# Quantised feed-forward: the steps of a token tile spread over several tiles in flight

**Profiler page.** The page is one execution under the profiler, slowest core; times in us unless marked ns, Lnnn a source line. Parts: engine busy times, 40 slices in busy tenths (PEclk is TensorE's granted clock), DMA queues, the critical chain, the costliest instruction groups (busy, mean ns, idle before and its releaser), DMA issues. The chain is left out here.

```text
span 5259.5 us, 57473 instructions
## 1 busy us (share of the span) xinstructions
PE 4122.2 (78%) x16596; PEld 2422.4 (46%) x16606; DVE 2946.2 (56%) x6449; ACT 2011.3 (38%) x4238; POOL 725.5 (14%) x750
## 2 busy tenths in 40 slices
PE   6556656656566374659999999789998999999999
PEld 3444444444444342326666767533333444444443
DVE  4999999999999935655666656533342000000001
ACT  5454454444444134543444444455552111111112
POOL 1223323222233220000000101011111000000000
PEclk7666766666667577778989898899999999999999
DMA  0000000000000010000000000000002000000000
GB/s 19 6 9 8 8 8 8 8 9 7 8 9 6 6 40 25 0 27 6 1 1 1 1 1 1 21 0 0 0 0 88 0 0 0 0 0 0 0 0 32
DMA packets 41587, 47.74 MB, mean 9 GB/s; under 512 B 5792, under 2 KB 34002, under 8 KB 40353
## 3 DMA queue, kind: packets, MB, share of 16 engines
q1 hardware_dynamic: 39264, 44.31, 2.5%
q0 software_dynamic: 1024, 0.28, 0.2%
q10 hardware_dynamic: 1088, 0.84, 0.1%
HBM read 36.47 MB, written 8.39 MB: 9 GB/s over the span
## 5 line engine op out<-in xcount | busy, mean ns | idle before, releaser
L411 DVE SCALAR_TENSOR_TENSOR all_x<-ffn_bank,ffn_row_scales,all_x 128x512 f32 (+1 forms) x16 | 12.0, 751 | 972.7 <-PE ffn_bank L367 972.7
L346 PE MATMUL ffn_bank<-ffn_hidden_a,ffn_h 128*128 128x512 f32 x1024 | 440.8, 592 | 0.0
L358 PE MATMUL ffn_bank<-ffn_hidden_b,ffn_h 128*128 128x512 f32 x1024 | 440.8, 592 | 0.0
L2406 DVE TENSOR_TENSOR mesa_far_products<-mesa_far_products 128x128 f32<-128x128 f32 (+22 forms) x656 | 427.1, 651 | 3.5
L2398 DVE TENSOR_TENSOR mesa_far_products<-mesa_U 128x1760 f32<-128x1760 f32 (+3 forms) x224 | 403.0, 1799 | 0.0
L358 PEld LDWEIGHTS ffn_bank<-ffn_hidden_b,ffn_h 128*128 128x128 f32 x1024 | 194.6, 190 | 244.9 <-issue 244.9
L346 PEld LDWEIGHTS ffn_bank<-ffn_hidden_a,ffn_h 128*128 128x128 f32 x1024 | 194.6, 190 | 244.9 <-issue 243.0
L1537 DVE TENSOR_REDUCE nsa_top<-nsa_scores 128x4 f32<-128x256 f32 (+2 forms) x384 | 181.8, 529 | 207.7 <-PE nsa_scores L1256 207.7
L1836 PE MATMUL mesa_bank<-mesa_identity,mesa_k_beta 128*128 128x128 f32 x64 | 21.2, 434 | 326.6 <-ACT mesa_solution L1986 326.6
L1895 PE MATMUL mesa_bank<-mesa_identity,mesa_o_normed 128*128 128x128 f32 x64 | 21.9, 446 | 312.3 <-POOL mesa_o_normed L2225 312.3
L2225 POOL TENSOR_TENSOR mesa_weights<-mesa_weights,all_x 128x512 f32<-128x512 f32 x128 | 248.6, 1959 | 107.0 <-ACT mesa_weights L2036 106.9
(11 more groups left out here) (457 smaller groups left out, 8843.1 us busy)
## 6 DMA issues: line engine op xcount, KB each, us to landing
mesa_x_chunk<-in_x SPq DMA_DIRECT2D x32, 128.0 KB, 2.5
mesa_x_residual<-in_x SPq DMA_DIRECT2D x32, 128.0 KB, 2.5
x_out<-mesa_wo_out SPq DMA_DIRECT2D x32, 128.0 KB, 2.2
all_x<-x_out SPq DMA_DIRECT2D x8, 512.0 KB, 7.6
ffn_h<-in_h1T SPq DMA_DIRECT2D x1, 4096.0 KB, 17.4
ffn_h<-in_h2T SPq DMA_DIRECT2D x1, 4096.0 KB, 26.4
x_out<-all_x SPq DMA_DIRECT2D x8, 512.0 KB, 3.1
nsa_mask_float<-in_nsa_mask SPq DMA_DIRECT2D x8, 136.0 KB, 2.0
```

The costliest lines, as they stand in the source:

```text
L346: mm = pe.matmul(ps[4 + m % 2][:], h1[:, c, m * P:(m + 1) * P], ha[:, c, :], start=c == 0, stop=c == CI - 1)
L358: mm = pe.matmul(ps[4 + m % 2][:], h2[:, c, m * P:(m + 1) * P], hb[:, c, :], start=c == 0, stop=c == CI - 1)
L2406: a = step(dve.tensor_tensor(far_p[:, 0:half * size, :], far_p[:, 0:half * size, :], far_p[:, (left - half) * size:left * size, :], ALU.add))
```

**Starting point.**

| what | value |
|---|---|
| median of three runs | 5267.89 us (5256.97 to 5268.83) |
| the profiled execution's own time | 5261.26 us |
| its span in the profile | 5259.5 us |
| mean granted clock of TensorE | 0.833 of full |
| busy over the span | PE 78%, DVE 56%, ACT 38%, POOL 14% |
| where the quantised feed-forward lies | weights landed at 1998.3 us, last add ends at 2314.1 us |

**Computes.**

```python
def _weight_quant(w):
    scale = 1.0 / jnp.clip(jnp.mean(jnp.abs(w)), 1e-05)
    wq = jnp.clip(jnp.round(w * scale), -1.0, 1.0) / scale
    return w + jax.lax.stop_gradient(wq - w)

def _act_quant(x):
    scale = 127.0 / jnp.clip(jnp.max(jnp.abs(x), axis=-1, keepdims=True), 1e-05)
    xq = jnp.clip(jnp.round(x * scale), -128.0, 127.0) / scale
    return x + jax.lax.stop_gradient(xq - x)

def _bitlinear(x, w):
    return jnp.einsum('bsi,oi->bso', _act_quant(x), _weight_quant(w))

gate = jax.nn.silu(_bitlinear(x, w_gate))
up = _bitlinear(x, w_up)
return _bitlinear(gate * up, w_down)          # then x = layernorm(x + this)
```

**Change tried.** The list of each engine per step now holds pieces of tiles k-2 to k+4, in another order, and pieces that lie outside the 32 tiles are left out at the ends. `h` has two buffers, `h_scales` four. The copies of the input tile move from ScalarE to GpSimd. The scales are made by two instructions in place of three, and the factors that scale back follow in pieces of their own (`back_x`, `back_h`). The sums of the weights' magnitudes are split between ScalarE (two) and VectorE (one), and the rounding of the weights between ScalarE (one pass) and VectorE (two passes); the input's first tiles are turned and rounded among them. The identity is loaded first, under a semaphore of its own.

```diff
-    sg, h = st.sb("silu", [P, INNER]), st.sb("h", [P, INNER])
+    sg, h = st.sb("silu", [P, INNER]), st.sb("h", [P, 2, INNER])
@@ TensorE
-            def step(n, j, left=X):
-                if left >= 1:
-                    gate_up(n + 1, (j + 1) % X)
-                if left >= 3:
-                    turn_x(n + 3, (j + 3) % X)
-                turn_hq(n)
-                down(n)
-                if left >= 3:
-                    turn_xq(n + 3)
-                turn_o(n)
+            def step(k, j):
+                down(k - 2)
+                turn_x(k + 4, j)
+                turn_xq(k + 2)
+                gate_up(k + 1, (j + 1) % X)
+                turn_o(k - 2)
+                turn_hq(k - 1)
+            pe.wait_ge(s["ident_here"], ONE + 16)
+            pe.wait_ge(s["consts"], ONE + 4)
+            turn_x(0, 0)
...
+            pe.wait_ge(s["wq_done"], ONE + 2)
             gate_up(0, 0)
+            pe.wait_ge(s["wq_done"], ONE + 3)
+            steps(pe, step)
@@ ScalarE
-                if left >= 1:
-                    silu(n + 1, (j + 1) % X)
-                copy_hq(n)
-                if left >= 4:
-                    copy_x(n + 4, j)
-                if left >= 1:
-                    round_h(n + 1, (j + 1) % 2)
-                if left >= 3:
-                    round_x(n + 3, (j + 3) % X)
-                scale_o(n, j % 2)
-                if left >= 3:
-                    copy_xq(n + 3, (j + 3) % X)
+            def step(k, j):
+                round_x(k + 3, (j + 3) % X)
+                round_h(k - 1, (j - 1) % X)
+                scale_o(k - 2, (j - 2) % X)
+                copy_xq(k + 2, (j + 2) % X)
+                silu(k + 1, (j + 1) % X)
+                copy_hq(k - 1)
+            def round_w(k):
+                act.wait_ge(s["wscale_done"], ONE + 1)
+                act.activation(wf[k][:], wf[k][:], ACT.Identity, bias=magic[:], scale=wscale[:, k:k + 1]).then_inc(s["wr_done"], 1)
@@ GpSimd
+            def copy_x(n, u):
+                if not isinstance(n, int) or n >= X:
+                    pool.wait_ge(s["x_turned"], n - X + 1 + ONE)
+                pool.tensor_copy(xc[:, u, :, :], xf[:, :, cols(n)]).then_inc(s["x_copied"], 1)
@@ VectorE
-                next_step(dve.tensor_scalar(m[:, u, 1:2], m[:, u, 0:1], 1e-5, None, ALU.max), 1)
-                next_step(dve.reciprocal(m[:, u, 2:3], m[:, u, 1:2]), 2)
-                dve.tensor_scalar(m[:, u, 3:4], m[:, u, 2:3], 127.0, None, ALU.mult).then_inc(step, 1)
+                dve.tensor_scalar(m[:, 1:2], m[:, 0:1], 1e-5, 1.0 / 127.0, ALU.max, ALU.mult).then_inc(step, 1)
+                dve.wait_ge(step, ONE + 2 * n + 1)
+                dve.reciprocal(m[:, 2:3], m[:, 1:2]).then_inc(step, 1)
...
-            def step(n, j, left=X):
-                if left >= 1:
-                    gated(n + 1, (j + 1) % X)
-                if left >= 3:
-                    scale_x(n + 3, (j + 3) % X)
-                if left >= 1:
-                    quant_h(n + 1)
-                if left >= 3:
-                    quant_x(n + 3)
-                add(n)
+            def step(k, j):
+                gated(k, j)
+                back_h(k, j)
+                quant_h(k - 1)
+                quant_x(k + 3)
+                scale_x(k + 4, j)
+                back_x(k + 4, j)
+                add(k - 2)
+            def clip_w(k):
+                dve.wait_ge(s["wr_done"], ONE + k + 1)
+                dve.tensor_scalar(wf[k][:], wf[k][:], -MAGIC, 1.0, ALU.add, ALU.min).then_inc(s["wc_done"], 1)
+                dve.wait_ge(s["wc_done"], ONE + k + 1)
+                dve.tensor_scalar(wq[k][:], wf[k][:], -1.0, None, ALU.max).then_inc(s["wq_done"], 1)
```

More of the change, by code:

```diff
@@ L768, in quantised_ffn @@
     wq = [st.sb(f"w_tern{k}", [P, 2 * INNER], BF16) for k in range(3)]
-    wabs = st.sb("w_abs", [P, 2 * INNER])
-    wr = st.sb("w_rounded", [P, 2 * INNER])
+    wabs = st.sb("w_abs", [P, 2, 2 * INNER])
     wsum, wmean, wscale = st.sb("w_sum", [P, 3]), st.sb("w_mean", [P, 3]), st.sb("w_scale", [P, 3])
-    wmean127 = st.sb("w_mean_127", [P, 3])
     count_w = st.sb("count_w", [P, P])
@@ L782, in quantised_ffn @@
     o = st.sb("o", [P, D])
-    xm = st.sb("x_scales", [P, X, 6])
-    hm = st.sb("h_scales", [P, 2, 5])
+    xm = st.sb("x_scales", [P, X, 5])
+    hm = st.sb("h_scales", [P, X, 4])
     ps_x = st.ps("xT", [P, D])
@@ L791, in quantised_ffn, with tile, steps @@
     ps_o = st.ps("out", [P, 2, D])
-    names = ("here consts wsum_done wtot_done wm_done wstep wq_done x_copied x_turned xmax xstep xr_done xq_done xq_turned "
-             "xqT_done gu_done silu_done h_done hmax hstep hr_done hq_done h_turned hqT_done down_done o_done o_turned "
+    names = ("here ident_here consts wsum_done wtot_done wm_done wscale_done wr_done wc_done wq_done x_copied x_turned xmax xstep xscaled xr_done xq_done xq_turned "
+             "xqT_done gu_done silu_done h_done hmax hstep hscaled hr_done hq_done h_turned hqT_done down_done o_done o_turned "
              "added h_half").split()
     s = {n: st.sem(n) for n in names}
+    FIRST, LAST = -4, N + 1
     def cols(n):
         return bass.ts(n, TT)
+    def tile(k):
+        return isinstance(k, int) and not 0 <= k < N
+    def steps(eng, step):
+        for k in range(X):
+            step(k, k)
+        with eng.Fori(0, N // X - 2) as i:
+            for j in range(X):
+                step(X * i + X + j, j)
+        for k in range(N - X, LAST + 1):
+            step(k, k % X)
     st.start_counters()
@@ L803, in _ @@
         def _(sp):
+            sp.dma_start(identf[:], io["identity"]).then_inc(s["ident_here"], 16)
             for k, name in enumerate(("q_gateT", "q_upT", "q_downT")):
                 sp.dma_start(wf[k][:], io[name].rearrange("p c n -> p (c n)")).then_inc(s["here"], 16)
-            sp.dma_start(identf[:], io["identity"]).then_inc(s["here"], 16)
         @block.tensor
         def _(pe):
[L810 to L814, removed]
             def turn_x(n, u):
+                if tile(n):
+                    return
                 pe.wait_ge(s["x_copied"], ONE + n + 1)
@@ L861, in turn_o @@
                 mm.then_inc(s["o_turned"], 1)
-            def step(n, j, left=X):
-                if left >= 1:
-                    gate_up(n + 1, (j + 1) % X)
-                if left >= 3:
-                    turn_x(n + 3, (j + 3) % X)
-                turn_hq(n)
-                down(n)
-                if left >= 3:
-                    turn_xq(n + 3)
-                turn_o(n)
-            for n in range(3):
-                turn_x(n, n)
-                turn_xq(n)
-            gate_up(0, 0)
@@ new lines, in _ @@
+            turn_x(0, 0)
+            pe.wait_ge(s["wsum_done"], ONE + 3)
+            pe.matmul(ps_o[:, 0, 0:3], count_w[:], wsum[:], start=True, stop=True).then_inc(s["wtot_done"], 1)
+            turn_x(1, 1)
+            turn_x(2, 2)
+            turn_xq(0)
+            turn_x(3, 3)
+            turn_xq(1)
+            pe.wait_ge(s["wm_done"], ONE + 1)
+            pe.wait_ge(s["wq_done"], ONE + 2)
+            gate_up(0, 0)
+            pe.wait_ge(s["wq_done"], ONE + 3)
+            steps(pe, step)
@@ L885, in _ @@
         @block.scalar
         def _(act):
[L887 to L896, removed]
@@ L898, in round_x @@
             def round_x(n, u):
-                act.wait_ge(s["xstep"], ONE + 5 * n + 5)
+                if tile(n):
+                    return
+                act.wait_ge(s["xstep"], ONE + 2 * n + 2)
                 act.wait_ge(s["xq_done"], ONE + n)
-                act.activation(xr[:], ps_x[:], ACT.Identity, bias=magic[:], scale=xm[:, u, 3:4]).then_inc(s["xr_done"], 1)
+                act.activation(xr[:], ps_x[:], ACT.Identity, bias=magic[:], scale=xm[:, u, 2:3]).then_inc(s["xr_done"], 1)
@@ L907, in silu @@
             def silu(n, u):
+                if tile(n):
+                    return
                 act.wait_ge(s["h_done"], ONE + n)
+                act.wait_ge(s["xscaled"], ONE + 2 * n + 2)
                 for f in range(2):
                     act.wait_ge(s["gu_done"], ONE + 4 * n + f + 1)
-                    act.activation(sg[:, f * HALF:(f + 1) * HALF], ps_g[f][:], ACT.Silu, scale=xm[:, u, 4:5]) \
+                    act.activation(sg[:, f * HALF:(f + 1) * HALF], ps_g[f][:], ACT.Silu, scale=xm[:, u, 3:4]) \
                         .then_inc(s["silu_done"], 1)
             def round_h(n, u):
-                act.wait_ge(s["hstep"], ONE + 4 * n + 4)
+                if tile(n):
+                    return
+                act.wait_ge(s["hstep"], ONE + 2 * n + 2)
                 act.wait_ge(s["hq_done"], ONE + n)
-                act.activation(hr[:], h[:], ACT.Identity, bias=magic[:], scale=hm[:, u, 3:4]).then_inc(s["hr_done"], 1)
+                act.activation(hr[:], h[:, u % 2, :], ACT.Identity, bias=magic[:], scale=hm[:, u, 2:3]).then_inc(s["hr_done"], 1)
             def copy_hq(n):
+                if tile(n):
+                    return
```

(143 more changed lines are left out.)

**Outcome.** Change in run time: -2.3%.

| | before | after |
|---|---|---|
| median | 5265.39 us (4 runs) | 5140.98 us (4 runs, 5135.44 to 5145.42) |
| ratio to before | | 0.9766, 95% interval 0.9749 to 0.9782 |
| profiled execution's own time, span | 5261.26 us, 5259.5 us | 5138.61 us, 5136.5 us |
| stage: landed weights to first gated product | 34.2 us | 17.2 us |
| stage: first to last gated product | 270.8 us, 8.74 us a tile | 162.1 us, 5.23 us a tile |

The kernel became 2.3% faster. The span fell by 123.0 us; the quantised feed-forward by 315.8 - 193.6 = 122.2 us, so that the other sublayers together kept their time to within 1 us. The prediction of 5187 us, 5160 to 5212 us, had the direction right and the gain too small: 81 us in place of 124 us.

The account below looks back on a forecast made before the run. The prediction took a chain around the engines to bound the old loop, and VectorE's list to be longest after. Start 17, loop 208 and tail 10 us make 235 in place of 316 us: 5268 to 5187 us, between 5160 and 5212.

Parts of the forecast that it names:

- A chain around the engines bounds the old loop: Old loop: no engine full; VectorE idles 51.0 us for the up product, ScalarE 50.1 us for the turned h.
- After the change VectorE has the longest list: Loop after the change: each piece gains about a step of slack, and VectorE then has the longest list of work.
- TensorE's ring: Loop after: gate, up, turn of h, its 1.0 us copy, down and turns, estimated 6 us at full clock.
- That list takes 5.9 us a tile: VectorE's list after: 5.4 us busy a tile, less two small scale instructions, plus short gaps, about 5.9 us.
- 6.7 us a tile, since some products would still run at half speed: Step of the loop after, taken as 6.7 us a tile from the old loop's granted clock of 0.79.
- the loop's term, 208 us: First to last gated product: predicted to fall from 270.8 to about 208 us.
- the allowance of 0.8 us a tile for the clock: Loop after: what the 6.7 us a tile holds above VectorE's list of 5.9 us, for products at half speed.
- About 17 us ahead of the loop in place of 34.2 us: Landed weights to first gated product: ScalarE and VectorE share sums and rounding, first tiles turned among them; about 17 us.
- A tail of about 10 us: Last gated product to last add: predicted to stay near 10 us, from 10.8 us.
- The copies on GpSimd would not be felt in the loop: Input tile copies moved to GpSimd: predicted to lie far ahead of their use.

**Why the prediction had the direction right and the size wrong.**

The main cause of the 124 us: the pieces of a token tile are laid over several steps and the gated product has two buffers, so that VectorE, whose list is now the longest, waits for nobody: ahead of the gated product it idled 59.9 us before and 1.5 us after. Other engines still wait, TensorE 1.1 us a tile for the copy of the turned h, but that does not hold VectorE up. The loop went from 8.74 to 5.23 us a tile, 109 of the 122 us that the stage lost. With the old order of the pieces put back alone the kernel took 5237 us; with one buffer of `h` put back alone, 5232 us; with the whole change, 5141 us. Each of the two is needed, and neither brings the gain by itself. The other 13.5 us of the 122 us are the start, 17.0 us shorter, less a tail 3.5 us longer.

- *A chain around the engines bounds the old loop.* Right. VectorE's wait for the up products, 51.0 us before, is gone after the change, and is back at 45.2 us with the old order alone.
- *After the change VectorE has the longest list.* Right, and shown: one more reduction of 1.2 us in that list made the kernel 37 us slower, 1.07 us a tile, with VectorE 95% busy.
- *TensorE's ring (gate, up, the turn of h, the copy of it, down and the turns) lies close behind, an estimated 6 us at full clock.* Too long: the step of 5.23 us holds it. TensorE was busy 120.05 us over 31 tiles, 3.9 us, and with the wait of 1.1 us for the copy its ring comes to an estimated 5.0 us.
- *That list takes 5.9 us a tile.* Too long. VectorE was busy 150.87 us over 31 tiles, 4.87 us, and the tile takes 5.23 us with the gaps. The estimate took VectorE's busy time from the old loop, 5.4 us a tile, took off two small instructions (154 ns each) and added gaps, some 0.8 us by this sum; the gaps are 0.36 us. The 5.4 us came from a window that holds 30 gated products and the tail, not 31 tiles; from the first to the last gated product VectorE was busy 171.58 us, 5.5 us a tile, so this reading did not make the list too long. The new list takes less busy time than the old one without those two instructions. In the new loop, instructions that wait for nothing start before the end of the one ahead: the add begins at 2065.33 and lasts 0.41 us, and the gated product behind it begins at 2065.66. In the old loop the add stood behind a wait and its whole length counted.
- *6.7 us a tile, since some products would still run at half speed.* This is the step that failed: the loop's term, 208 us, measured 162.1 us. Of the 46 us too much, some 25 us are the allowance of 0.8 us a tile for the clock, which should have been next to nothing at the measured 0.98, and some 21 us the list of 5.9 in place of 5.23 us. The prediction expected a busier TensorE to keep its clock better, and yet priced the loop as if much of the low clock would stay, when the low clock came with TensorE's own waits. In the old loop TensorE stood idle for 2.2 us in the mean ahead of the turn of the rounded x and for 1.1 us ahead of the down product (64.2 us in 29 waits, 33.1 us in 30, from 2040 to 2300 us), and then ran much of gate and up at 1.2 GHz. The waits before, one step of the timeline, and a window of that step with the granted clock at 0.50 (columns: length, busy us of TensorE, its weight loads, VectorE, ScalarE and GpSimd, granted clock, DMA):

```profile
PE ffn_xqT_bank L828 <- DVE ffn_x_quantised L1004: 64.2, 29, 2.6
PE ffn_out L854 <- ACT ffn_h_quantisedT L922: 33.1, 30, 1.1
...
2141.76 0.29 PE L828 MATMUL ffn_xqT_bank<-ffn_identity_b,ffn_x_quantised 128*128 128x128 bf16 x2 [2.57 <-DVE ffn_x_quantised L1004]
...
2142.43 1.72 PE L838 MATMUL ffn_gate<-ffn_w_tern,ffn_x_quantisedT 128*128 128x512 bf16 x4 [0.16 <-issue]
...
2143.95 1.91 PE L838 MATMUL ffn_up<-ffn_w_tern,ffn_x_quantisedT 128*128 128x512 bf16 x4
...
2145.15 1.59 DVE L1014 SCALAR_TENSOR_TENSOR ffn_h<-ffn_up,ffn_x_scales,ffn_silu 128x512 f32<-128x512 f32 x2 [2.31 <-PE ffn_up L838]
...
2143.00:2145.90 2.90, 2.90 (x9) 1.24 (x8) 0.75 (x1) 1.37 (x2) 0.00 (x0) 0.50 0.00 0
```

  The same four matmuls of the up product take 1.03 us in the new loop, at 2.4 GHz, where the wait ahead of the turn of x is gone. The wait ahead of the down product is still there, 28.6 us in 25 waits from 2030 to 2170 us, at a granted clock of 0.98 (the wait, and one step of the timeline after):

```profile
PE ffn_out L871 <- ACT ffn_h_quantisedT L943: 28.6, 25, 1.3
...
2060.82 1.05 PE L871 MATMUL ffn_out<-ffn_w_tern,ffn_h_quantisedT 128*128 128x256 bf16 x8 [1.10 <-ACT ffn_h_quantisedT L943]
...
2062.08 1.03 PE L851 MATMUL ffn_gate<-ffn_w_tern,ffn_x_quantisedT 128*128 128x512 bf16 x4
...
2062.95 1.03 PE L851 MATMUL ffn_up<-ffn_w_tern,ffn_x_quantisedT 128*128 128x512 bf16 x4
```

  That the idling of the old loop causes its low clock was shown by giving TensorE useless matmuls in its waits in the old order: the clock rose from 0.79 to 0.99 and the kernel became 34 us faster, 5203 us (one run) against 5237 us. How much idling it takes is not shown: with one buffer of `h` TensorE idled 3.3 us in a step of 7.46 us that was granted 1.00, while the loop as a whole was granted 0.83. The Trainium skill, page "TensorE: Matmul & The Clock Gate", section "Loop structure matters more than you think", says that whether matmuls stay at full clock is determined by the loop nest. These runs agree: with the order of the pieces alone put back the clock in the loop fell from 0.98 to 0.79.
- *About 17 us ahead of the loop in place of 34.2 us.* Right: 17.2 us.
- *A tail of about 10 us.* Too short: 14.3 us against 10.8 us before. More pieces of the last tiles now lie behind the last gated product (three adds in place of two), and the clock is 0.68 there, with TensorE idling between them: the last two down products take 1.89 us each, against 1.05 us in the loop.
- *The copies on GpSimd would not be felt in the loop.* Right: 0.40 us each, and VectorE shows no added time (its reduction of `h`, which runs beside them, takes 1.22 us before and after).

The sum of the measured terms, 17.2 + 162.1 + 14.3 = 193.6 us in place of the predicted 235 us, moves the predicted 5187 us to 5146 us, 5 us from the measured median. Left open is how close TensorE's ring comes to VectorE's list in the loop after: the 5.0 us is an estimate, and from 2030 to 2170 us TensorE waits for VectorE's rounded h 0.3 us at most. A kernel with more work on that ring was not tried.

**What to carry to other kernels.**

When a loop's wait is taken out and TensorE's clock stood below full there, ask first what TensorE did between its matmuls: if the wait that goes was also its idling, the clock can come back with it, as here from 0.80 to 0.98, and the new step was the longest engine's list with no allowance for the clock. Take that list from starts to starts, since instructions with no wait between them overlapped here. A new order and a new buffer can be worth little apart and much together: with the rest of the change, the shorter start included, each alone brought 24 and 29 us, both 124 us, so that trying them one at a time could have thrown both away.

**What the runs showed of the hardware.**

Idle TensorE can cost more than useless work on it: in the old order of the pieces 21 extra matmuls a step made the loop 0.97 us a tile shorter (8.26 to 7.29 us), as the granted clock rose from 0.79 to 0.99.

A GpSimd copy of 128x256 took 0.40 us in the loop and 1.38 us where it ran beside a pass of VectorE over a 128x2048 weight matrix. From the timeline after, with VectorE's next instruction, the second half of the rounding of x:

```profile
2003.99 1.23 DVE L1076 TENSOR_SCALAR ffn_w_tern<-ffn_w_float 128x2048 bf16<-128x2048 f32 x1
2004.10 1.38 POOL L991 COPY ffn_x_tile<-all_x 128x256 f32 x1 [2.78 <-PE ffn_xT L830]
...
2005.14 0.49 DVE L1025 TENSOR_SCALAR ffn_x_quantised<-ffn_x_rounded 128x256 bf16<-128x256 f32 x1
...
2014.24 0.40 POOL L991 COPY ffn_x_tile<-all_x 128x256 f32 x1 [4.93 <-PE ffn_xT L830]
```

VectorE's pass kept its 1.23 us, but its next instruction, which began while the copy still ran, took 0.49 us in place of 0.29 us in the loop. So the copy paid about 1.0 us and VectorE about 0.2 us behind it; the same happened at 2007.92 us, with 1.39 and 0.49 us. The Trainium skill, page "GPSIMD Engine Reference", section "1. Specifications", says that GpSimd shares its SBUF interfaces with VectorE, with contention against VectorE instructions in a 2-port performance mode or with two SBUF inputs. The longer copy and the longer instruction behind it agree with contention; the trace does not show the mode of VectorE's instructions.
